# Gate products to the 10th and 16th block, and the last 22 expert tiles turned by VectorE

### What is the reference?

```python
# gated cross attention over 77 text tokens
f = layernorm(x)
h = tanh((text @ Ws)[:, None] + (f @ W)[:, :, None] + b)      # token x text x 256
att = softmax(h @ w + mask)                                   # token x text
txt = att @ text
x = x + tanh(g0) * (tanh(txt @ Wcw + bcw) * f + tanh(txt @ Wcb + bcb))
# mixture of experts, 8 experts, the 2 best for each token
n = layernorm(x)
p, e = top2(softmax(n @ router.T))
x = x + tanh(g1) * sum_k p_k * gelu(n @ w1[e_k].T) @ w2[e_k].T   # hidden size 1024
```

### What was edited?

`gate_projections` goes on TensorE from behind block 2 to behind block 9, and on VectorE from behind block 4 to behind block 15. In the sequence of steps, turn_x is left only up to tile 17. From tile 18 on VectorE turns the rows itself: 16 transposes of 32 x 32 squares, each instruction taking the squares of both halves of the features, straight from xs to xsT, which becomes double. x_out(i) is now placed ahead of y_out(i-2), so two steps ahead instead of one; its transposes wait for the rows and for the up product of tile i-2, which read the same half of xsT. With QUADS = 4 the loop covers steps 20 to 35.

```diff
-        xsT = sb("xsT", [P, DC, P])
+        xsT = sb("xsT", [P, 2, DC, P])
+        SQ = 32
@@ up (TensorE)
-                                       w1_st[:, par, c, k * P:(k + 1) * P], xsT[:, c, :],
+                                       w1_st[:, par, c, k * P:(k + 1) * P], xsT[:, par, c, :],
@@ quarter (TensorE)
-                    if q == 0 and k == 2:
+                    if q == 0 and k == 9:
                         gate_projections()
@@ step (TensorE)
-                if following:
+                if turned:
                     turn_x(i + 1, (slot4 + 1) % 4, turned)
@@ the sequence of steps (TensorE)
-            step(14, 2, 8, True, 4)
-            step(15, 3, 8, True, 5, late=lambda: settle("count", NQ - 1))
-            for i in range(16, SURE + 1):
-                step(i, i % 4, i // 2 + 1, True, (i + 1) // 4 + 1)
+            step(14, 2, 8, 4)
+            step(15, 3, 8, 5, late=lambda: settle("count", NQ - 1))
+            step(16, 0, 9, 5)
+            for i in range(17, SURE + 1):
+                step(i, i % 4, i // 2 + 1)
@@ x_out (VectorE)
+            def x_out(i, slot4, count=None):
+                if count is None:
+                    dve.wait_ge(xsT_ps_ok, i + 1)
+                    v.tensor_copy(xsT[:, slot4 % 2].rearrange("p c k -> p (c k)"), xsT_ps).then_inc(xsT_ok, 1)
+                else:
+                    dve.wait_ge(xs_in[slot4], 16 * count)
+                    dve.wait_ge(h_ps_ok, i - 1)
+                    for b in range(0, P, SQ):
+                        for d in range(0, P, SQ):
+                            ins = v.transpose(xsT[d:d + SQ, slot4 % 2, :, b:b + SQ],
+                                              xs[b:b + SQ, slot4, 0:D].rearrange("p (c k) -> p c k", c=DC)[:, :, d:d + SQ])
+                    ins.then_inc(xsT_ok, 1)
@@ quarter (VectorE)
-                        if k == 4:
+                        if k == 15:
                             gate_projections()
@@ the sequence (VectorE)
-            x_out(18, 2)
+            x_out(18, 2, 5)
             y_out(16, 0)
-            x_out(19, 3)
+            x_out(19, 3, 5)
             y_out(17, 1)
-            x_out(20, 0)
+            x_out(20, 0, 6)
             y_out(18, 2)
+            x_out(21, 1, 6)
             with dve.Fori(0, QUADS) as n:
                 for u in range(1, 5):
-                    x_out(SURE + 1 + u + 4 * n, (SURE + 1 + u) % 4)
                     y_out(SURE - 1 + u + 4 * n, (SURE - 1 + u) % 4)
+                    x_out(SURE + 2 + u + 4 * n, (SURE + 2 + u) % 4, n + (SURE + 2 + u) // 4 + 1)
```

More of the change, by code:

```diff
@@ L764, in quarter, with step @@
                         settle(PE_S[k], q - 1)
-            def step(i, slot4, count, following, turned=None, late=lambda: None):
+            def step(i, slot4, count, turned=None, late=lambda: None):
                 par = slot4 % 2
@@ L789, in _ @@
             turn_x(14, 2, 4)
-            step(14, 2, 8, True, 4)
-            step(15, 3, 8, True, 5, late=lambda: settle("count", NQ - 1))
-            for i in range(16, SURE + 1):
-                step(i, i % 4, i // 2 + 1, True, (i + 1) // 4 + 1)
+            step(14, 2, 8, 4)
[3 more added lines that the diff above has]
+                step(i, i % 4, i // 2 + 1)
             with pe.Fori(0, QUADS) as n:
                 for u in range(1, 5):
-                    step(SURE + u + 4 * n, (SURE + u) % 4, 2 * n + (SURE + u) // 2 + 1, True,
-                         n + (SURE + u + 1) // 4 + 1)
+                    step(SURE + u + 4 * n, (SURE + u) % 4, 2 * n + (SURE + u) // 2 + 1)
             for i in range(LOOP_END, NT):
-                step(i, i % 4, i // 2 + 1, i < NT - 1, (i + 1) // 4 + 1)
+                step(i, i % 4, i // 2 + 1)
             e = expert(NT - 1)
@@ L1040, in table @@
                     tlink(v.tensor_tensor(worked[:], worked[:], taken[:, E:2 * E], ALU.add))
-            def x_out(i, slot4):
-                dve.wait_ge(xsT_ps_ok, i + 1)
-                v.tensor_copy(xsT[:].rearrange("p c k -> p (c k)"), xsT_ps).then_inc(xsT_ok, 1)
+            def x_out(i, slot4, count=None):
[10 more added lines that the diff above has]
+                    ins.then_inc(xsT_ok, 1)
                 if not (isinstance(i, int) and i < 4):
@@ L1112, in _ @@
             y_out(15, 3)
-            x_out(18, 2)
+            x_out(18, 2, 5)
             y_out(16, 0)
-            x_out(19, 3)
+            x_out(19, 3, 5)
             y_out(17, 1)
-            x_out(20, 0)
+            x_out(20, 0, 6)
             y_out(18, 2)
+            x_out(21, 1, 6)
             with dve.Fori(0, QUADS) as n:
                 for u in range(1, 5):
-                    x_out(SURE + 1 + u + 4 * n, (SURE + 1 + u) % 4)
                     y_out(SURE - 1 + u + 4 * n, (SURE - 1 + u) % 4)
+                    x_out(SURE + 2 + u + 4 * n, (SURE + 2 + u) % 4, n + (SURE + 2 + u) // 4 + 1)
             for i in range(LOOP_END, NT):
-                if i < NT - 1:
-                    x_out(i + 1, (i + 1) % 4)
                 y_out(i - 1, (i - 1) % 4)
+                if i < NT - 2:
+                    x_out(i + 2, (i + 2) % 4, (i + 2) // 4 + 1)
             y_out(NT - 1, (NT - 1) % 4)
```

### Where does the old version spend its time?

One profiled execution on the slowest core, in us unless ns is written; L12 is line 12 of the kernel. 1 busy time (PEld: TensorE's weight loads), 2 busy tenths in 40 slices (PEclk: granted clock), 3 DMA queues, 4 the chain that ended last, 5 costly groups with the idle time before them and its releaser, 6 DMA issues.

```text
span 572.4 us, 10197 instructions
## 1 busy us (share of the span) xinstructions
PE 515.1 (90%) x3432; PEld 334.3 (58%) x3433; DVE 343.3 (60%) x1141; ACT 359.6 (63%) x349; POOL 110.3 (19%) x96
## 2 busy tenths in 40 slices
PE   7887969667699979989979999999999999999993
PEld 5422323102254534545535555787999999999992
DVE  4589998899875799995799985474111111111110
ACT  1878999999988999999999997231111111111110
POOL 2000000050001152201262000144322222222222
PEclk9689989879889999999999999999999999999998
DMA  4100970045413046233246533359756666656541
GB/s 131 38 0 20 370 283 0 1 152 186 157 68 89 11 143 204 56 121 102 75 145 184 166 105 103 92 164 279 219 179 182 182 186 181 181 180 184 174 102 18
DMA packets 32831, 77.47 MB, mean 135 GB/s; under 512 B 4471, under 2 KB 25591, under 8 KB 26647
## 3 DMA queue, kind: packets, MB, share of 16 engines
q1 hardware_dynamic: 24848, 67.22, 34.6%
q0 software_dynamic: 7344, 9.72, 9.1%
q10 hardware_dynamic: 599, 0.02, 0.1%
HBM read 60.65 MB, written 16.29 MB: 134 GB/s over the span
## 4 chain that ended last, share of the span: by engine, by line
PE 59%; ACT 24%; DVE 10%; DMA 3%; issue 2%; SPq 2%; POOL 1%; POOLq 0%; DVEq 0%
PE h_ps L715 21%; PE y_bank L727 19%; PE rho L680 13%; ACT hbuf L568 12%; ACT hbuf L574 9%; DVE hbuf L886 5%; PE misc L660 3%; PE xsT_bank L669 2%; PE xsT_bank L703 1%; DMA w_st<-in_w 1%; ACT hgT L597 1%; DMA hgT<-in_x 1%; SPq L371 1%; DMA out<-y_sb,meta 1%; ACT L597 1%
## 5 line engine op out<-in xcount | busy, mean ns | idle before, releaser
L568 ACT ACTIVATE hbuf<-hbuf 128x2048 f32<-128x2048 f32 (+3 forms) x160 | 232.2, 1500 | 23.5 <-DVE hbuf L886 23.1
L886 DVE TENSOR_SCALAR hbuf<-featT,txtb 128x512 f32<-128x512 f32 x490 | 202.8, 481 | 24.0 <-PE rho L680 22.8
L680 PE MATMUL rho<-hbuf,wpad 128*32 128x512 f32 x1232 | 171.1, 633 | 37.8 <-ACT hbuf L574 23.2
L715 PEld LDWEIGHTS h_ps<-xsT,w_st 128*128 128x128 f32 x1280 | 150.5, 193 | 28.4 <-issue 26.3
L715 PE MATMUL h_ps<-xsT,w_st 128*128 128x128 f32 x1280 | 156.5, 279 | 2.0 <-issue 1.4
L727 PE MATMUL y_bank<-w_sb,hgT 128*128 x640 | 149.7, 384 | 1.7 <-DVE y_sb L1058 1.7
L597 ACT ACTIVATE hgT<-h_ps 128x1024 f32<-128x1024 f32 x40 | 40.8, 1020 | 162.4 <-PE h_ps L715 162.3
L727 PEld LDWEIGHTS y_bank<-w_sb,hgT 128*128 128x128 f32 x640 | 117.3, 190 | 36.3 <-issue 22.5
L512 POOL DMA_INDIRECT out<-y_sb,meta x40 | 65.3, 1631 | 301.1 <-DVE y_sb L1058 164.4
L680 PEld LDWEIGHTS rho<-hbuf,wpad 128*32 128x32 f32 x1232 | 29.3, 111 | 122.4 <-ACT hbuf L574 52.0
L574 ACT ACTIVATE hbuf<-featT,txtb 128x512 f32<-128x512 f32 x126 | 83.2, 707 | 0.0
(11 more groups left out here) (131 smaller groups left out, 185.4 us busy)
## 6 DMA issues: line engine op xcount, KB each, us to landing
w_st<-in_w SPq DMA_DIRECT2D x40, 1024.0 KB, 4.9
w_sb<-in_w SPq DMA_DIRECT2D x8, 1024.0 KB, 14.5
xs<-row_scratch SPq DMA_DIRECT2D x40, 132.5 KB, 4.6
row_scratch<-pad SPq DMA_DIRECT2D x33, 132.5 KB, 20.7
x_res<-in_x SPq DMA_DIRECT2D x4, 512.0 KB, 5.9
out<-x_res SPq DMA_DIRECT2D x4, 512.0 KB, 3.8
hgT<-in_x SPq DMA_DIRECT2D x3, 512.0 KB, 4.0
out<-y_sb,meta POOLq DMA_INDIRECT x40, 6.3
```

The source lines that it names most:

```text
L568: ins = s.activation(h, h, ACT.Tanh)
L680: ins = t.matmul(rho[q % 2][32 * j:32 * j + 32, :], wpad[:, c, 31 - r:63 - r], hbuf[:, k % HB, j, :], start=(k == 0), stop=(last and c == ...
L715: ins = t.matmul(h_ps[:, k * P:(k + 1) * P], w1_st[:, par, c, k * P:(k + 1) * P], xsT[:, c, :], start=(c == 0), stop=(c == DC - 1))
L886: ins = v.tensor_scalar(hbuf[:, k % HB, j:j + 1, :], featT[:, c, q:q + 1, :], txtb[:, c, bb, CG * r + j:CG * r + j + 1], None, ALU.add)
```

### How long did it take before?

| | us |
|---|---|
| median of 3 runs | 571.24 (570.67 to 574.21) |
| the profiled execution | 574.44 |
| its span | 572.4 |
| mean granted clock of TensorE | 0.965 of 2.4 GHz |
| busy: TensorE, ScalarE, VectorE, GpSimd | 515.1, 359.6, 343.3, 110.3 |

### Faster or slower?

The edit saved 1.3% of the run time.

| | before | changed |
|---|---|---|
| median, us | 571.92 | 564.15 (562.45 to 566.84) |
| ratio to before, with its 95% interval | | 0.9872 (0.9826 to 0.9918) |
| the profiled execution, us | 574.44 | 562.45 |
| its span, us | 572.4 | 560.7 |

The changed kernel is 7.3 us faster by the ratio (4.7 to 10.0), 7.8 by the medians. A second set of five rounds gave 0.9858 (0.9823 to 0.9893). The forecast was 563.2 us, 8.0 us less. The two profiled executions stand 11.7 us apart. That is more than the medians do: the profiled execution of before took 2.5 us more than the median of its kernel, and that of the changed kernel 1.7 us less than its own. The experiments show part of the reason.

The account below looks back on a forecast made before the run. ScalarE was the engine to watch in the tanh blocks, TensorE was full in the expert loop. Savings of 3.2 and 4.8 us sum to 8.0 off the 571.24 us median: 563.2 us, range 559.7 to 568.0.

Parts of the forecast that it names:

- Part 1: Tanh blocks: moving gate products and copies later removes VectorE's wait and ScalarE's hole; 3.2 us, ends 1.5 and 5.3.
- TensorE loses less: Blocks 3 to 9, gate products gone: a gain taken to cancel in part against copies costing up to 0.56 us.
- the hole itself: ScalarE's idle time of 4.03 us before 31.38, ahead of block 5; claimed gone, with 0.8 us coming back at block 7.
- Part 2: Expert tiles 18 to 39: VectorE turns the rows, so TensorE loses two transposes a tile; 4.8 us.
- The term 20 x 0.22: Steps of tiles 19 to 38: 0.22 us of turning leaves TensorE's path in each; 4.4 us.
- The term for step 18: Step 18, whose turn waited for its rows: up to 0.57 us off, taken as 0.4 us.
- The price of a transpose: Expert loop on VectorE: 0.19 us each for 16 transposes, 3.0 us a tile, hidden in a step of 7.03.
- The new waits: Expert loop: meta operations wait a step earlier for an add's landing, scaling queued behind; 3 us to spare.
- A: First quarter: later ScalarE holes swallow most of VectorE's lead, only the expert-tile turning pays; 566 us, chance 0.10.
- B: Expert loop: adds, each waiting for the last's landing, keep steps at about 7.2 us; 567.5 us, chance 0.08.
- C: Expert loop: a VectorE transpose costs 0.42 us, its cycle of 7.65 us exceeds TensorE's 7.03; 576 us, chance 0.04.
- D: TensorE's granted clock: a moved warm or cold stretch is worth about 2 us either way; no chance of its own.

Follow-up runs that it names:

- r_part1: Kernel before with only the gate products moved behind block 9 and their copies behind block 15; ratio 0.9949 to before, 2.9 us less, median 568.73.
- r_part2: Changed kernel with gate products and copies back behind blocks 2 and 4, VectorE still turning the later tiles; ratio 0.9917 to before, 4.8 us less.
- r_wait_more: Kernel before with gate products behind block 4 instead of block 2 on TensorE, copies unmoved; ratio 1.0085 to before, 4.9 us more.
- r_warm_before: Kernel before with eight matmuls nobody reads added on TensorE ahead of block 0; ratio 0.9963 to before, 2.1 us less.
- r_both: The changed kernel unchanged, run again; ratio 0.9858 to before, 8.1 us less, median 563.65.
- r_short: Changed kernel with the last two of eight down matmuls left out from tile 20 on; one execution, 545.96 us.
- r_tr32: Changed kernel with 16 more VectorE transposes a tile, 32 in all, the added ones written to unread memory; one execution, 607.45 us.

### Why was the prediction right, point by point?

**The sum.** 8.0 us forecast; 7.3 by the ratio of the first comparison, 8.1 by the second, 7.8 between the first medians. That it fits this closely is partly luck: terms inside both parts were off and made up for each other.

**Part 1, 3.2 us forecast.** 2.9 us (1.5 to 4.4) measured alone. The single steps hold in `r_part1`, whose clock was as in the rows the forecast was made from: block 5 begins without a hole, and 0.68 us of 0.8 come back ahead of block 7. At block 18 the lead is 59.83 - 55.17 = 4.7 us there, not 3.2.

The forecast let "TensorE loses less" cancel against the copies. The copies cost 0.48 us (the hole between blocks 16 and 17), but more came back than that. Later holes of ScalarE shrank with the lead: 0.57 us ahead of 45.83 are gone, and the 1.20 us ahead of block 14 are 0.86. TensorE's clock came back as well: all four traces with the gate products early (before, `r_part2`, `r_wait_more`, `r_warm_before`) fall to between 0.60 and 0.66 in a stretch between 31 and 39 us, behind a wait of TensorE of 1.95 to 4.01 us, and all eight traces with part 1 have 1.00 there.

The other miss is the hole itself: its 4.03 us were read from an execution with a slow clock from 19 to 27 us, and in `r_part2` and `r_warm_before` it is 1.26 and 1.56 us. Between `r_part2` and the changed kernel, whose clocks were alike (0.64 and 0.93, 0.68 and 0.90), part 1 still gives 3.2 us at block 18 (57.06 - 54.15, and 0.28 by which the changed kernel was late at block 3), of which the hole is only 1.26. So 3.2 us was near for a reason other than the one forecast. Two misses of opposite sign.

**Part 2, 4.8 us forecast.** 4.8 us (2.9 to 6.5) measured alone; in the profiled pair 4.3 - 0.3 = 4.0. The term 20 x 0.22 = 4.4 came out as 4.3. The term for step 18, 0.4 us, is the one that was mis-sized: it was -0.3 in the profiled pair. Tile 18 to tile 19 took 7.60 us in before and 7.35 in `r_part1` with TensorE turning, 7.91, 7.90 and 7.31 with VectorE. (In that order before, `r_part1`, the changed kernel, `r_part2` and `r_both`; in the last the weights of tile 18 came late, 1.77 us, and the rows of tile 19 were there in time.) So nothing was gained there, and that the median meets 4.8 to the tenth is chance.

**The price of a transpose.** 0.19 us was taken; it is 0.248 us from start to start (16 in 3.97), 4.0 us a tile instead of 3.0. I had leaned on the smallest row, four operations of 2 elements; the row with 64 elements and 0.23 us was the nearer one. In the loop that costs nothing. At tile 19 it costs what was said of 0.23 us: up starts about half a us later. From the Trainium skill (VectorE: DVE Perf Modes, The TRN2 errata) I had taken the table row with 58 cycles, an estimate of 127 ns, half of what the trace has. The same section of the Trainium skill says right below the table that this row comes out too low and that the measured fixed term is about 150 cycles; by that the estimate is (150 + 64)/0.96 = 223 ns, and the trace, with 236 ns, is near it. The Trainium skill's rule to turn 128x128 on TensorE (same page, Rules for kernel authors) holds for the lone turn: two transposes there cost 0.22 us of TensorE, 16 on VectorE cost 4.0 us. The trace disagrees with it for the loop, where the cheap engine was the full one.

**The new waits.** No wait for an add and 3 us to spare, said the forecast. In the loop the scaling waits about 2.2 us for TensorE (2.4 at most) and nothing else of VectorE waits. Taken as the forecast took it, from the next add going out (475.44) to the scaling (478.28), 2.8 us are spare. VectorE's own idle time is 2.15 us of the step instead of 3, because the transposes are longer.

**The rivals.** A (only part 2 pays) has fallen with `r_part1`. B (the adds set the pace) has fallen with `r_short`. C (a transpose at 0.42 us) didn't come; its mechanism is real, since `r_tr32`, which is as if each of the 16 cost 0.5 us, is at 607.45 us. By its formula the change would break even at 0.40 us, and the measured 0.248 leaves room. D, the granted clock, was named as worth 2 us either way. It is: the pair of profiled executions overstates the change by about 4 us. Of this 2.2 us can be read at one place. Up to 147 us the changed kernel is 5.7 us ahead (the rho product behind TensorE's wait of 3.07 us starts at 147.00 instead of 152.69); then the clock of before was 0.50 from 154 to 158 us and a half up product took 3.78 us, where the changed kernel's took 2.05, and by the next half it is 7.9 us ahead (154.25 to 162.17).

### What carries over to other kernels?

Work that one engine hands to another belongs where the receiver comes late, not where the sender is free: the same two copies cost 3.3 to 6.1 us of waiting behind block 4, by the clock, and half a us behind block 15. A step can be moved to an engine that does it eighteen times slower, if the fast one is full and the slow one's whole round stays below the step; check the round, and the first tile of the sequence by itself, because its rows may land too late for the slow way. And before a stall is priced from a single trace, look at the granted clock ahead of it.

### What did the runs show of the hardware?

- A VectorE transpose of 32 partitions x 64 float32 elements lasts 0.236 us, and 16 in a row, to changing groups of 32 partitions, start 0.248 us apart. They do not overlap, while other small operations of VectorE here start before the one ahead of them has ended (four L957 of 128x8, 0.15 us each, in 0.37 us in the kernel before).
- TensorE's granted clock in the first 27 us differs from one execution to the next with the same work: 0.50 and 0.50 in the windows from 19 to 27 us in before and `r_part1`, 0.64 and 0.93 in `r_part2`. The matmuls of the first route products (16) took 3.58 us in before and 1.95 in the changed kernel.
- A chain of indirect adds, each waiting for the last one's landing, kept up with steps of 7.245, 7.03 and 6.16 us beside a load of 1 MB in each step.
